# A feed-forward block with rows turned by DMA, a ring of three units and a new split of its down projection

**Trace summary.** One profiled execution on the slowest core, in us unless ns is written; L12 is line 12 of the kernel. 1 busy time (PEld: TensorE's weight loads), 2 busy tenths in 40 slices (PEclk: granted clock), 3 DMA queues, 4 the chain that ended last, 5 costly groups with the idle time before them and its releaser, 6 DMA issues. The chain is left out here.

```text
span 1494.6 us, 28851 instructions
## 1 busy us (share of the span) xinstructions
PE 1358.9 (91%) x11489; PEld 921.9 (62%) x11489; DVE 1174.0 (79%) x1929; ACT 1020.0 (68%) x1592; POOL 73.0 (5%) x238
## 2 busy tenths in 40 slices
PE   3496999999999999999999999999999999759877
PEld 2464677667766676667666766676667667535443
DVE  7746788878887888878887888888887788748778
ACT  2537786787677767776678667866787667626770
POOL 0000000100000000000000001000000000000025
PEclk9698999999999999999999999999999999879999
DMA  7015467766675666667666657676666496754222
GB/s 279 8 54 84 93 115 150 133 119 110 143 136 119 113 145 123 120 114 163 110 132 114 154 107 122 115 162 106 125 119 116 92 190 119 124 134 160 57 67 74
DMA packets 493856, 180.13 MB, mean 121 GB/s; under 512 B 468988, under 2 KB 471852, under 8 KB 492700
## 3 DMA queue, kind: packets, MB, share of 16 engines
q1 hardware_dynamic: 493724, 178.29, 58.9%
HBM read 46.92 MB, written 13.89 MB: 41 GB/s over the span
## 5 line engine op out<-in xcount | busy, mean ns | idle before, releaser
L815 ACT ACTIVATE p_parts<-probs,linv 112x974 f16<-112x974 f32 x240 | 260.2, 1104 | 102.9 <-DMA p_t<-p_parts 84.7
L961 DVE TENSOR_REDUCE mx<-sc 112x2 f32<-112x1948 f32 x128 | 279.5, 2184 | 53.5 <-PE sc L736 50.2
L972 DVE SCALAR_TENSOR_TENSOR p_parts<-probs,linv,p_parts 112x974 f16<-112x974 f32 x240 | 285.9, 1228 | 20.9 <-ACT p_parts L815 20.2
L806 ACT ACTIVATE probs<-sc,nbias,scales 112x974 f32<-112x974 f32 x240 | 276.7, 1160 | 34.6 <-DVE p_parts L972 27.7
L666 PE MATMUL pj<-wkv_hi,xt_hi 128*128 128x256 f16 x1024 | 279.9, 273 | 0.0
L667 PE MATMUL pj<-wkv_lo,xt_hi 128*128 128x256 f16 x1024 | 279.5, 273 | 0.0
L668 PE MATMUL pj<-wkv_hi,xt_lo 128*128 128x256 f16 x1024 | 279.4, 273 | 0.0
L666 PE MATMUL pj<-xt_hi,wkv_hi 128*128 128x487 f16 x512 | 190.8, 373 | 0.8 <-DVE xt_lo L937 0.4
L667 PE MATMUL pj<-xt_lo,wkv_hi 128*128 128x487 f16 x512 | 190.5, 372 | 0.0
L668 PE MATMUL pj<-xt_hi,wkv_lo 128*128 128x487 f16 x512 | 189.6, 370 | 0.0
L751 PE MATMUL ob<-p_t,v_hi 128*64 128x224 f16 x2048 | 161.1, 262 | 4.7 <-issue 3.6
(11 more groups left out here) (193 smaller groups left out, 2231.5 us busy)
## 6 DMA issues: line engine op xcount, KB each, us to landing
rows<-in_ctx SPq DMA_DIRECT2D x8, 1280.0 KB
kv_raw<-in_L_xcond_Wkv SPq DMA_DIRECT2D x4, 1024.0 KB, 9.1
p_t<-p_parts SPq DMA_TRANSPOSE x240, 4.7
rows<-in_x SPq DMA_DIRECT2D x8, 448.0 KB
x_res<-in_x SPq DMA_DIRECT2D x8, 448.0 KB, 3.9
x_scratch<-x_res SPq DMA_DIRECT2D x8, 448.0 KB, 4.3
xn_scratch<-x_res SPq DMA_DIRECT2D x8, 448.0 KB, 4.2
rows<-xn_scratch SPq DMA_DIRECT2D x8, 448.0 KB, 6.7
```

Source lines behind the costliest of these rows:

```text
L806: nc.scalar.activation(probs_of(ts)[0:QT, a, :].rearrange("q (n k) -> q n k", n=2), sc[0:QT, a, :, 0:KH], ACT.Exp, bias=nbias[0:QT, a:a + ...
L815: nc.scalar.activation(parts_of(ts)[0:QT, a, 0, 0:KEYS], probs_of(ts)[0:QT, a, :], ACT.Copy, scale=linv[0:QT, a:a + 1]).then_inc(p_hi_done, 1)
L961: nc.vector.tensor_reduce(mx[0:QT], sc[0:QT, :, :, 0:KH], AX.XY, ALU.max).then_inc(mx_ready, 1)
L972: nc.vector.scalar_tensor_tensor(parts_of(ts)[0:QT, a, 1, 0:KEYS], probs_of(ts)[0:QT, a, :], linv[0:QT, a:a + 1], parts_of(ts)[0:QT, a, 0, ...
```

**Starting point.**

| | us |
|---|---|
| median of 3 runs (lowest, highest) | 1491.59 (1490.13, 1496.63) |
| profiled execution, its own time | 1496.37 |
| its span in the profile | 1494.6 |
| PE busy in the span | 1358.9 (91%) |
| DVE busy | 1174.0 (79%) |
| ACT busy | 1020.0 (68%) |
| POOL busy | 73.0 (5%) |
| first row tile of the feed-forward block rounded, in the chain of waits | 1339.01 |
| first gate product, in the chain of waits | 1346.15 |

**Reference program.**

```python
def _act_fake_quant(x, clip_factor):
    scale = jax.nn.sigmoid(clip_factor) * jnp.max(jnp.abs(x)) / QMAX
    return jnp.clip(_ste_round(x / scale), -QMAX - 1.0, QMAX) * scale
...
xq = _act_fake_quant(x, clip_x[0])
gate = jnp.einsum('bsh,ih->bsi', xq, _weight_fake_quant(w_gate))
up = jnp.einsum('bsh,ih->bsi', xq, _weight_fake_quant(w_up))
h = _act_fake_quant(jax.nn.silu(gate) * up, clip_down[0])
return jnp.einsum('bsi,hi->bsh', h, _weight_fake_quant(w_down))
...
x = x + _L0_xcond_ref(ctx_1024, _layernorm(x, axis=-1), cond_1024, cond_1024, ...)
x = x + _L0_ffn_ref(_layernorm(x, axis=-1), L0_ffn_clip_x, L0_ffn_clip_down, ...)
```

**Modification.** In attention the second buffer of the last batch gets semaphores of its own for its transposes, so a transpose no longer waits for the one before it, and 30 products whose result is not read stand before the product that shares the row maximum. In the feed-forward block the row tiles of groups 1 to 3 and the down weights are turned by DMA instead of TensorE and ScalarE; the PSUM ring of the units has three places and the integer tiles of the hidden values three; maxima are taken over two to four units at once; VectorE rounds row tiles 0 and 2 and hidden tile 0; ScalarE writes 12 of the 16 integer tiles and VectorE 4; VectorE adds the residual in place of GpSimd; unread products of 128 columns stand in front of the stage and around the sharing of the hidden maximum.

```diff
+        def turned_at(ts, a):
+
+            if ts < LAST_BATCH:
+                return p_turned[a], 16 * (ts + 1)
+            if spare(ts):
+                return spare_turned[a], 16 * ((ts - LAST_BATCH) // 2 + 1)
+            return p_turned[a], 16 * (LAST_BATCH + (ts - LAST_BATCH) // 2 + 1)
+
...
                 def turn_probs(ts, a):
 
                     sp.wait_ge(p_lo_done, 2 * ts + a + 1)
-                    if ts >= LAST_BATCH:
-                        sp.wait_ge(p_turned[a], 16 * ts)
                     if ts >= 4:
                         sp.wait_ge(pv_done, ts // 2 - 1)
                     j, slot = ts % 2, ts // 2 % 2
                     sp.dma_start_transpose(p_t[:, slot, a, :, j * QT:(j + 1) * QT],
-                                           parts_of(ts)[0:QT, a, :, :].rearrange("q a k -> q (a k)")).then_inc(p_turned[a], 16)
+                                           parts_of(ts)[0:QT, a, :, :].rearrange("q a k -> q (a k)")).then_inc(turned_at(ts, a)[0], 16)
 
...
+                for _ in range(30):
+                    nc.tensor.matmul(ob[0:QT, :], o_hi[:, 0, 0:QT], t["wo_hi"][:, 0, :], start=True, stop=True)
...
-D_AT = dict(enumerate((18, 20, 27, 29)))
+D_AT = dict(enumerate((8, 19, 30, 34)))
 SCALE_AT = 41
-TURNS = [(-1, "x", m) for m in range(TPG)] + sorted(
-    [(X_AT[m] + 2, "x", m) for m in X_AT] + [(D_AT[C - 1] + 3 + i, "d", i) for i in range(NI)])
+HR = 3
+GUR = 3
+ROUND_BY_DVE = (0, 2)
+TOP_SPANS = [(g, i0, i1) for g in range(RG) for i0, i1 in (((0, 4), (4, 8), (8, NI)) if g < RG - 1 else ((0, 4), (4, 8), (8, 10), (10, NI)))]
+LATE_TURNS = [(kind, k) for _, kind, k in sorted([(X_AT[m], "x", m) for m in X_AT] + [(D_AT[r] + 2, "d", r) for r in D_AT])]
+WHOLE_BY_DVE = (0, 5, 10, 15)
...
-        wt = ctx.enter_context(nc.psum_tensor("wt", [P, 2, 2 * 512], BF16))
-        gu = ctx.enter_context(nc.psum_tensor("gu", [P, 4, 512], F32))
+        gu = ctx.enter_context(nc.psum_tensor("gu", [P, 2, GUR, 512], F32))
+        wt = gu[:, :, GUR - 1, :].bitcast(BF16)
...
                 load_weights(FIRST_I, NI, "wb_loaded")
                 sp.dma_start(d_raw, w_down.rearrange("(r p) n -> p r n", p=P)).then_inc(S["d_loaded"], 16)
-                for g in range(2, RG):
-                    sp.wait_ge(S["x_whole"], TPG * (g - 1))
-                    if g == RG - 1:
-                        sp.wait_ge(done["xn_stored"], 16 * B)
-                    load_group(nc, sp, t["rows"], done, xn_dram, g)
-                sp.wait_ge(S["d_whole"], C)
+                sp.wait_ge(S["x_whole"], TPG)
+                load_group(nc, sp, t["rows"], done, xn_dram, 2)
+                for kind, k in LATE_TURNS:
+                    if kind == "x":
+                        sp.wait_ge(S["x_whole"], k + 1)
+                        sp.dma_start_transpose(xq_t[:, :, k * QT:(k + 1) * QT], x_int[q, k % 2, :]).then_inc(S[f"x_turned{k % 2}"], 16)
+                        if k == 2 * TPG - 1:
+                            sp.wait_ge(done["xn_stored"], 16 * B)
+                            load_group(nc, sp, t["rows"], done, xn_dram, RG - 1)
+                    else:
+                        sp.wait_ge(S["d_whole"], k + 1)
+                        if k:
+                            sp.wait_ge(S["d_turned"], 16 * k)
+                        sp.dma_start_transpose(wd_t[:, :, k * P:(k + 1) * P], d_int[:, k, :]).then_inc(S["d_turned"], 16)
                 sp.wait_ge(done["x2_stored"], 16 * B)
...
-                pool.wait_ge(S["x2_loaded"], 16)
-                for n in range(NRT):
-                    pool.wait_ge(S["down_free"], n + 2)
-                    nc.gpsimd.tensor_tensor(o_rows[q, n % 2, :], o_rows[q, n % 2, :], x2[q, n, :], ALU.add).then_inc(S["out_ready"], 1)
 
...
-                    if n >= 2:
-                        pe.wait_ge(S["h_done"], n - 1)
+                    if n >= GUR:
+                        pe.wait_ge(S["h_done"], n - GUR + 1)
                     for a, s in ((0, "gate_full"), (1, "up_full")):
                         for c in range(C):
-                            ins = nc.tensor.matmul(gu[:, 2 * a + n % 2, 0:GR], wgu_t[:, a, i, c * P:(c + 1) * P],
+                            ins = nc.tensor.matmul(gu[:, a, n % GUR, 0:GR], wgu_t[:, a, i, c * P:(c + 1) * P],
                                                    xq_t[:, c, g * GR:(g + 1) * GR], start=(c == 0), stop=(c == C - 1))
                         ins.then_inc(S[s], 1)
-                    for k, u in enumerate(TURNS):
-                        if u[0] == n:
-                            turn(k)
...
+                keep_busy(34)
                 share_top()
-                pe.wait_ge(S["down_free"], 1)
-                pe.wait_ge(S["copied"], len(TURNS))
+                for _ in range(50):
+                    nc.tensor.matmul(dn[:, 0, 0:P], identb[:], identb[:], start=True, stop=True)
+                pe.wait_ge(S["d_turned"], 16 * C)
                 for n in range(NRT):
-                    pe.wait_ge(S["h_whole"], n + 1)
+                    pe.wait_ge(*whole_tile(n))
...
+                def round_hidden(m):
                     part = hidden[:, m]
                     nc.scalar.activation(part, part, ACT.Identity, bias=magic[:], scale=a_inv[:, 1:2]).then_inc(S["h_rounded"], 1)
+
+                def whole_hidden(m):
+                    act.wait_ge(S["h_clipped"], m + 1)
+                    if m >= HR:
+                        act.wait_ge(S["down_full"], m - HR + 1)
+                    nc.scalar.activation(h_int[:, m % HR], hidden[:, m], ACT.Identity, bias=neg_magic[:]).then_inc(S["h_whole_a"], 1)
+
+                for m in range(1, NRT):
+                    round_hidden(m)
+                    if m > 1 and m - 1 not in WHOLE_BY_DVE:
+                        whole_hidden(m - 1)
+                if NRT - 1 not in WHOLE_BY_DVE:
+                    whole_hidden(NRT - 1)
 
...
                     rows = xg[q, g % 2, m % TPG, :]
-                    dve.wait_ge(S["x_rounded"], m + 1)
+                    if m in ROUND_BY_DVE:
+                        dve.wait_ge(done["x_loaded0"], 32)
+                        c.link(nc.vector.tensor_scalar(rows, rows, a_inv[q, 0:1], MAGIC, ALU.mult, ALU.add))
+                    else:
+                        dve.wait_ge(S["x_rounded"], m + 1 - sum(k < m for k in ROUND_BY_DVE))
...
-                        dve.wait_ge(S["turned"], [u[1:] for u in TURNS].index(("x", m - 2)) + 1)
+                        dve.wait_ge(*turned_rows(m - 2))
...
+                    for k, span in enumerate(TOP_SPANS):
+                        if NI * span[0] + span[2] == n:
+                            top_of(k)
...
+                first = hidden[:, 0]
+                dve.wait_ge(S["a_inv_ready"], 1)
+                c.link(nc.vector.tensor_scalar(first, first, a_inv[:, 1:2], MAGIC, ALU.mult, ALU.add))
+
+                def clip_hidden(m):
+                    part = hidden[:, m]
+                    if m:
+                        dve.wait_ge(S["h_rounded"], m)
                     nc.vector.tensor_scalar(part, part, MAGIC - QMAX - 1.0, MAGIC + QMAX, ALU.max, ALU.min).then_inc(S["h_clipped"], 1)
-                    dve.wait_ge(S["h_clipped"], m + 1)
-                    nc.vector.tensor_scalar(whole, part, MAGIC, None, ALU.subtract).then_inc(S["h_whole"], 1)
-
-                whole_hidden(0)
+                    if m in WHOLE_BY_DVE:
+                        dve.wait_ge(S["h_clipped"], m + 1)
+                        if m >= HR:
+                            dve.wait_ge(S["down_full"], m - HR + 1)
+                        nc.vector.tensor_scalar(h_int[:, m % HR], part, MAGIC, None, ALU.subtract).then_inc(S["h_whole_v"], 1)
+
+                clip_hidden(0)
+                clip_hidden(1)
+                clip_hidden(2)
+                dve.wait_ge(S["x2_loaded"], 16)
                 for n in range(NRT):
-                    if n + 1 < NRT:
-                        whole_hidden(n + 1)
+                    if n + 3 < NRT:
+                        clip_hidden(n + 3)
                     dve.wait_ge(S["down_full"], n + 1)
                     if n >= 2:
                         dve.wait_ge(S[f"stored{n % 2}"], 16 * (n // 2))
                     nc.vector.scalar_tensor_tensor(o_rows[q, n % 2, :], dn[q, n % 2, :], a_scale[q, 1:2], d_scale[q], ALU.mult,
                                                    ALU.mult).then_inc(S["down_free"], 1)
+                    dve.wait_ge(S["down_free"], n + 2)
+                    nc.vector.tensor_tensor(o_rows[q, n % 2, :], o_rows[q, n % 2, :], x2[q, n, :], ALU.add).then_inc(S["out_ready"], 1)
```

More of the change, by code:

```diff
@@ L504, in attention @@
         linv_ready, p_hi_done, p_lo_done = sem("linv_ready"), sem("p_hi_done"), sem("p_lo_done")
-        p_turned = [sem("p_turned0"), sem("p_turned1")]
+        p_turned, spare_turned = [sem("p_turned0"), sem("p_turned1")], [sem("spare_turned0"), sem("spare_turned1")]
         pv_done, o_hi_done, o_split = sem("pv_done"), sem("o_hi_done"), sem("o_split")
@@ L742, in weigh @@
```

(113 more changed lines are left out.)

13 lines of the change are left out of this document (3 added, 10 removed).

**After the run.** New time over old: 0.9919, so faster.

The changed kernel took 1480.24 us (median of five runs, 1478.96 to 1485.73) against 1494.03 us for the kernel before (median of five, two of them new). The ratio is 0.9919 with a 95% interval of 0.9893 to 0.9945, that is 8 to 16 us.

What follows compares the result with a forecast made beforehand. The prediction took VectorE's work to bound the unit stage and the old down projection. From 1491.6 us it took 5 for the units, 9.5 for the end and 2 for warm products, giving 1475 us, range 1467 to 1483.

Steps and rivals of the forecast that it cites:

- the down projection: Hidden scale to last eviction: VectorE's 3.15 us a tile falls to about 2.3, the stretch from 52.1 to 43 us, 9 us gained.
- products at the full clock: Start of the feed-forward stages: unread products keep TensorE warm, 1 to 2 us gained, entered in the sum as 2.
- The end, from the hidden scale on: Down projection, 9 us gained, and the residual add at the end, 0.7 more; entered in the sum as 9.5 us.
- The 43 us: Down projection: ScalarE's 15 roundings and 12 writes of 1.4 us, 38 us, then two tiles' products of 2.6 us.
- I put the stage's gain at 5 us: Unit stage, 85 us: ring of three, batched maxima and 27 fewer ScalarE copies bring it near VectorE's 70 us; net gain 5.
- The first it had named: Unit stage, fifth unit: VectorE waits for the first turned row tile behind bulk loads, with two x_int buffers; costs 5 to 6 us.
- Attention, counted as nothing: Attention: new semaphores and unread products in a pause of TensorE, for which no gain was counted.
- GpSimd's silence: Down projection: VectorE's integer write costs 1.77 us while GpSimd adds the residual and 0.81 us while it is idle.
- The rival: Unit stage: slow DMA turns stall VectorE at every second row tile, adding 10 us; time 1490 us; within 0.5% had 0.09.

**Why the prediction landed in its range, and which of its steps failed.**

The prediction was 1475 us, 1467 to 1483, which is 16.6 us below the 1491.6 it started from. Measured were 1480.24 us and a gain of 8 to 16 us, 12.1 by the ratio. The direction was right, and the down projection was rightly the larger part. That the time fell inside the range is partly luck, since errors of both signs stood in the sum. By the profiles the stage of the 44 units came out 9.2 us worse than forecast (4.2 lost, 5 to be gained), and 2 us counted for products at the full clock were not there. The end, from the hidden scale on, came out 3.8 us better (13.3 in place of 9.5), and 1.7 us came ahead of the row scale, where nothing was counted. The spans differ by what is left, 10.8 us.

**The down projection is the cause of the gain: right in what bound it before, undercounted in size, and bound by another engine after.** The prediction said that VectorE set the pace there with 3.15 us a tile, and that moving twelve of sixteen integer writes to ScalarE and silencing GpSimd leaves about 43 us from the hidden scale to the last eviction. It is 42.4 us. With this part alone put into the old kernel, the kernel took 1482.5 us against 1496.3 (ratio 0.9907, 0.9885 to 0.9928), so it carries the whole measured gain. The prediction gave 9 us for it, since it took 52.1 us for the old stretch; the true figure is 55.1. It had read the eviction at 1487.00 in the chain of waits as the last. The timeline of the kernel before (start us, us, engine, line, operation, idle before) has another behind it:

```profile
1487.00 0.74 DVE L1307 SCALAR_TENSOR_TENSOR o_rows<-dn,a_scale,d_scale 112x512 f32<-112x512 f32 x1
1487.81 1.26 POOL L1115 TENSOR_TENSOR o_rows<-o_rows,x 112x512 f32<-112x512 f32 x1 [1.40 <-DVE o_rows L1307]
1489.75 0.75 DVE L1307 SCALAR_TENSOR_TENSOR o_rows<-dn,a_scale,d_scale 112x512 f32<-112x512 f32 x1 [2.02 <-PE dn L1174]
```

The 43 us were added up from ScalarE's roundings and writes, 38 us, and two tiles of products behind them, 5.2 us. In the trace of the changed kernel ScalarE's list ends sooner, 35.8 us after the hidden scale:

```profile
1471.63 1.31 ACT L1256 ACTIVATE h_int<-hidden,neg_magic 128x1232 bf16<-128x1232 f32 x1
```

What ends last is TensorE, which goes through its last twelve tiles without a wait, 2.40 us each. That the two sums agree within a microsecond is luck.

**"I put the stage's gain at 5 us": this is the step that failed.** The 44 units, from the row scale to the hidden scale, took 100.3 us in place of 96.1, 4.2 more. The prediction compared VectorE's 70 us of work with the 85 the stage took, and supposed that a PSUM ring of three and the joined maxima would bring the stage near the work. (It also counted 27 copies by ScalarE as gone; 23 are, as the first four row tiles are still turned by TensorE.) VectorE's work did fall, from 70.7 to 67.7 us, but its idle time grew. Two waits stood in the way, and each was taken away on the chip. The first it had named: the first row tile turned by DMA landed 11.7 us after its issue, behind the bulk loads, and VectorE stood 4.0 us at the reuse of its buffer. With four buffers for these tiles the stage took 94.9 us. The prediction had charged 5 to 6 us for this wait, about what it cost, so it doesn't explain the miss: without it the stage would still have gained 1.2 us and not some ten. The second it had not seen. A maximum over four units (1.93 us) and the maximum of a down-weight block (1.54 us) follow each other on VectorE, at three of the four blocks in the same unit; ScalarE stands in order behind the scale of that block, then rounds it before the next silu, and VectorE then waits for silu. With each block moved one unit later, on top of the four buffers, the stage took 89.7 us and the kernel 1476.8 against 1496.2 (ratio 0.9869, 0.9843 to 0.9895). With maxima taken unit by unit instead it took 92.3 us, although that is 4.4 us more work for VectorE. So the joined maxima saved work and lost time as long as the blocks stood behind them; with the blocks moved, the joined ones were in the fastest kernel. Single maxima with moved blocks were not tried. These stretches are of one execution each, and the differences of 5.2 and 2.7 us are well above the 1.1 us by which one and the same stage differed. What is left, 6.2 us of idling for silu, is one wait of 1.55 us at each of the four blocks.

**Products at the full clock, "1 to 2 us": not there.** Without any of the unread products the kernel took 1483.5 us against 1496.3 (ratio 0.9913), which is the change's 0.9919 within the intervals; the down stretch was 0.4 us longer. At the start of the unit stage the clock had fallen to 0.50 again while TensorE stood for row tiles, before the first gate product. At the down projection the products at the full clock only stand at the first tiles, for ScalarE and for an eviction, so slower products there hide.

**Attention, counted as nothing: not settled.** The changed kernel had its row scale 1.7 us earlier, but two executions with the same old attention code lay 4.4 us apart. The semaphores of their own were not tried by themselves.

**GpSimd's silence.** The prediction took it as the reason for writes of 0.81 in place of 1.77 us. With the add back on GpSimd and all else changed, the down projection took 3.1 us longer (45.5 us from the hidden scale to the last eviction, ratio 0.9939). Two of VectorE's four writes took 1.75 us again, and in the ring of two output buffers eviction, add (1.77 us) and store (2.26 us) follow each other; how the 3.1 us divide is not shown. So the silence is the smaller part of the 12.7 us gained there. The silence with all writes left on VectorE was not run. An estimate from the durations measured: eviction 0.75, clip 0.79, write 0.80 and add 0.69 make 3.0 us a tile in place of 3.15, some 2 us for 16 tiles, so the moved writes are the larger part that way round too.

**The rival**, a time of 1490 us through slow DMA turns at every second row tile, did not come: one turn was slow and the median of the twelve was 2.4 us from issue to landing. The loss behind the loads was real, but happened once.

**What to carry to other kernels.**

Where two engines hand work to each other in order, ask at which unit two long side jobs meet, before adding up busy time: here moving four jobs by one unit shortened the stage by 5 us, and joining 44 short maxima into 13 long ones cost more than it saved while such a job stood right behind a long one. A small DMA that a tight ring depends on should not stand behind bulk loads in the same queue, or its ring needs enough places to outlast them. And before a stretch is priced from the chain of waits, check by the count of its group that the row taken as the last really is the last. When one engine's list is made shorter, price the next one too: here TensorE's products, 2.40 us a tile, were the new floor.

**What the runs showed of the hardware.**

A DMA transpose of 112 x 512 BF16 from and to on-chip memory took 2.4 us from issue to landing in the median of twelve, and 11.7 us when issued at 1349.9 us behind loads that ran at 404 GB/s in the window from 1350 us. "DMA: Bandwidth & Descriptors" of the Trainium skill ("Queues, rings and completion order") says that each DMA engine takes up descriptors in the order of the ring; the late landing of this one agrees.

VectorE's write of 128 x 1232 FP32 to BF16 took 0.80 us with GpSimd idle and 1.76 us with a GpSimd add under way, while the clip ahead of it kept 0.79 us and GpSimd's add grew from 1.26 to 1.76 us. In the timeline of the kernel before the three overlap:

```profile
1453.00 0.79 DVE L1296 TENSOR_SCALAR hidden<-hidden 128x1232 f32<-128x1232 f32 x1
1453.16 1.76 POOL L1115 TENSOR_TENSOR o_rows<-o_rows,x 112x512 f32<-112x512 f32 x1 [1.40 <-DVE o_rows L1307]
1453.82 1.76 DVE L1298 TENSOR_SCALAR h_int<-hidden 128x1232 bf16<-128x1232 f32 x1
```

The add starts inside the clip and is longer by 0.5 us; the write starts inside the add, and ends 0.66 us after it. Where, with the add on GpSimd in the changed kernel, a clip started inside an add, it was the clip that grew, to 1.02 us, and it too ended 0.66 us after the add. That looks like turns taken and not like a shared rate. "SBUF — State Buffer" of the Trainium skill ("SBUF: two separate sides") describes the port pair that VectorE and GpSimd share as an exclusive lock held for a whole instruction; these rows agree with it.

The same write takes ScalarE 1.31 us, more than VectorE alone needs, and was still the better place for it, since VectorE had the longer list. And the program before the row scale scattered by some 6 us between the profiled executions of all these kernels (1334.1 to 1340.4 us), so a change of a few microseconds is better read from a stretch than from the total.
